# Attention pooling of 64 rows a core: three spread groups of 16 rows and one turned block instead of two and two

## The diff under test

- 48 rows are spread in three groups of 4 quads; the last 16 rows are turned in two groups of 2 quads. `x_tok` is half as large.
- The matmuls for the row of w2 and for the bias stand behind pair 0 (before: behind pair 2), and the bias has its place in `s_bank` instead of `w_banks`. VectorE computes `wx` and the first dot weights before it builds quad 3.
- `dots(0)` follows the constants as one piece; before, quad 4 stood between its halves. `relu_dots` takes a range of quads as `x_dots` did.
- The turned exponentials go to `h_bank[0]`, the late sums to `h_bank[1]` and `h_bank[2]`, and those of the last group to `s_bank` and `h_bank[0]`.
- The hidden values of the very last row go to `s_bank`, and VectorE instead of ScalarE does its relu.
- On VectorE, the mask and maximum of group 3 stand in the middle of the weighted sums of half 4; the product for `y` comes after the last relu. The exponentials stand at new places among ScalarE's relus.
- On GpSimd, quad 6 is built before the mask is scaled.

```diff
@@ -18,8 +18,8 @@
 
 
 
-GROUP_QUADS = [4, 4, 2, 2, 2, 2]
-SPREAD_GROUPS = 2
+GROUP_QUADS = [4, 4, 4, 2, 2]
+SPREAD_GROUPS = 3
 BLOCKS = QUADS // PLACES
 BLOCK_ROWS = PLACES * QUAD
 GROUPS = len(GROUP_QUADS)
...
@@ -126,8 +125,8 @@
 
 
 
-        w2_row_ps, bias_ps, const_ps = (w_banks[:, 2, 0:H], w_banks[:, 2, H:H + ROWS],
-                                        w_banks[:, 2, H + ROWS:H + ROWS + BLOCKS])
+        w2_row_ps, const_ps = w_banks[:, 2, 0:H], w_banks[:, 2, H:H + BLOCKS]
+        bias_ps = s_bank[:, TOKENS:TOKENS + ROWS]
         w1a_ps = w_banks[:, QUAD - 1, 0:H]
 
         def of(name):
@@ -154,6 +153,12 @@
                 return w_banks[:, pair - H_BANKS, :]
             return h_bank[(pair if pair < H_BANKS else pair - EARLY_PAIRS) % H_BANKS]
 
+        def hidden_of(row):
+            pair, i = divmod(row, PAIR)
+            if row == ROWS - 1:
+                return s_bank[:, 0:TOKENS]
+            return hidden_bank(pair)[:, i * TOKENS:(i + 1) * TOKENS]
+
         def dot_weights(row):
 
             return x_weights[:, row * USED:(row + 1) * USED]
@@ -170,14 +175,17 @@
 
         def turned_ps(k):
 
-            return w_banks[0:PART_TOKENS, k % 2, 0:CHUNKS * HALF * QUAD].rearrange("p (c n) -> p c n", c=CHUNKS)
+            at = (k - SPREAD_GROUPS) * 256
+            return h_bank[0][0:PART_TOKENS, at:at + CHUNKS * HALF * QUAD].rearrange("p (c n) -> p c n", c=CHUNKS)
 
         def summed_ps(k, r):
 
-            return h_bank[r][:, 0:D_ONE] if k == GROUPS - 1 else w_banks[:, 2 + r, 0:D_ONE]
+            if k < GROUPS - 1:
+                return h_bank[1 + r][:, 0:D_ONE]
+            return (s_bank, h_bank[0])[r][:, 0:D_ONE]
 
         x_loaded = [sem(f"x_loaded{i}") for i in range(len(X_CHUNKS))]
-        x_tok_loaded = [sem(f"x_tok_loaded{i}") for i in range(2)]
+        x_tok_loaded = sem("x_tok_loaded")
         first_loaded, second_loaded, w2_row_loaded, mask_loaded = (
             sem("first_loaded"), sem("second_loaded"), sem("w2_row_loaded"), sem("mask_loaded"))
         zeros_set, ones_set, columns_zeroed, scores_cleared = (
...
@@ -256,9 +265,9 @@
                                     w2_lin[:, :].unsqueeze(2).to_broadcast([P, PLACES, PARTS]), ALU.subtract
                                     ).then_inc(w2_placed, 1)
             build_w(POOL_QUADS[1])
+            build_w(POOL_QUADS[2])
             pool.wait_ge(mask_loaded, 16)
             mask_low_for(0)
-            build_w(POOL_QUADS[2])
             pool.wait_ge(const_ready, 1)
             mask_add_for(0)
             build_w(POOL_QUADS[3])
...
@@ -319,34 +327,30 @@
             act.wait_ge(bias_summed, 1)
             nc.scalar.activation(bias[:, 0:ROWS], bias_ps, ACT.Identity, bias=of("b1")).then_inc(bias_ready, 1)
             act.wait_ge(bias_ready, 1)
-            for quad in range(0, 5):
+            for quad in range(0, 4):
                 relus(quad)
             exps_of(0)
-            for quad in range(5, 9):
+            for quad in range(4, 8):
                 relus(quad)
             exps_of(1)
-            for quad in range(9, 12):
+            for quad in range(8, 12):
                 relus(quad)
             exps_of(2)
             relus(12)
             relus(13)
             exps_of(3)
             relus(14)
+            relus(15)
             exps_of(4)
-            relus(15)
-            exps_of(5)
-            scale_rows(4)
+            scale_rows(3)
 
 
         @block.vector
         def _(dve):
-            def build_row(row, w1a):
-                nc.vector.scalar_tensor_tensor(w_eff[:, row, :], of("w1c"), of("cand")[:, row:row + 1], w1a,
-                                               ALU.mult, ALU.add).then_inc(built, 1)
-
             def build_w(quad):
                 for row in range(quad * QUAD, (quad + 1) * QUAD):
-                    build_row(row, w1a_ps)
+                    nc.vector.scalar_tensor_tensor(w_eff[:, row, :], of("w1c"), of("cand")[:, row:row + 1], w1a_ps,
+                                                   ALU.mult, ALU.add).then_inc(built, 1)
 
             def dot_weights_of(j):
                 block_x = x_weights[:, j * BLOCK_ROWS * USED:(j + 1) * BLOCK_ROWS * USED + PLACES]
@@ -375,14 +379,20 @@
                 nc.vector.scalar_tensor_tensor(kept, upper_halves(less[:, :]), of("less_middle"), less[:, :], ALU.mult,
                                                ALU.add).then_inc(parts_ready, 1)
 
-            def weighted_sums(half):
+            def invert_totals(half):
                 k, start = HALVES[half]
                 dve.wait_ge(spread, (half + 1) * HALF * QUAD)
                 rows = rows_of_half(k, start)
-                places = w_banks[:, :, 0:HALF * W_HALF].rearrange("p g (r t) -> p r g t", t=W_HALF)
                 nc.vector.reciprocal(inv_total[:, rows].rearrange("p (r g) -> p r g", g=QUAD),
-                                     places[:, :, :, TOKENS]).then_inc(totals_read, 1)
-                for g in range(QUAD):
+                                     spread_places()[:, :, :, TOKENS]).then_inc(totals_read, 1)
+
+            def spread_places():
+                return w_banks[:, :, 0:HALF * W_HALF].rearrange("p g (r t) -> p r g t", t=W_HALF)
+
+            def weighted_sums(half, quadrants=range(QUAD)):
+                k, start = HALVES[half]
+                places = spread_places()
+                for g in quadrants:
                     for r in range(HALF):
                         row = row_of(k, start + r, g)
                         done = nc.vector.tensor_tensor_reduce(
@@ -411,15 +421,11 @@
             nc.vector.memset(s_bank[:, 0:TOKENS], 0.0).then_inc(scores_cleared, 1)
             nc.vector.memset(const_ps, 0.0).then_inc(scores_cleared, 1)
             dve.wait_ge(first_loaded, 16)
-            build_row(0, of("w1a"))
             dve.wait_ge(w1a_copied, 1)
-            for row in range(1, QUAD):
-                build_row(row, w1a_ps)
+            build_w(0)
             build_w(1)
-            build_w(3)
             dve.wait_ge(second_loaded, 16)
             dve.wait_ge(w2_row_summed, 1)
-            dve.wait_ge(bias_ready, 1)
             for i, part in enumerate(("w1a", "w1c")):
                 nc.vector.tensor_tensor_reduce(wx_product[:, i, :], w2_row_ps, of(part), scale=of("a"), scalar=0.0,
                                                op0=ALU.mult, op1=ALU.add, accum_out=wx[:, i:i + 1]
@@ -427,47 +433,43 @@
             dve.wait_ge(columns_zeroed, 2)
             dve.wait_ge(wx_ready, 2)
             dot_weights_of(0)
+            build_w(3)
+            dve.wait_ge(bias_ready, 1)
             for part in range(PARTS):
                 nc.vector.tensor_copy(bias_of_place[:, :, :, part * PLACES:(part + 1) * PLACES],
                                       bias[:, :].rearrange("p (j r g) -> p j g r", r=PLACES, g=QUAD)
                                       ).then_inc(bias_placed, 1)
             build_w(5)
-            dve.wait_ge(const_summed, 1)
-            nc.vector.tensor_scalar(row_const[:, :], const_ps, of("b2"), None, ALU.add).then_inc(const_ready, 1)
             for j in range(1, BLOCKS):
                 dot_weights_of(j)
             build_w(8)
+            dve.wait_ge(const_summed, 1)
+            nc.vector.tensor_scalar(row_const[:, :], const_ps, of("b2"), None, ALU.add).then_inc(const_ready, 1)
             build_w(12)
-            mask_and_max(0)
-            cut(0)
-            weighted_sums(0)
-            weighted_sums(1)
-            mask_and_max(1)
-            cut(1)
-            weighted_sums(2)
-            mask_and_max(2)
-            weighted_sums(3)
+            for k in range(SPREAD_GROUPS):
+                mask_and_max(k)
+                cut(k)
+                invert_totals(2 * k)
+                weighted_sums(2 * k, range(0, 2))
+                if k == SPREAD_GROUPS - 1:
+                    mask_and_max(3)
+                weighted_sums(2 * k, range(2, QUAD))
+                invert_totals(2 * k + 1)
+                weighted_sums(2 * k + 1)
+            copy_turned(3)
+            dve.wait_ge(last_h_ready, 1)
+            nc.vector.tensor_scalar(relu[:, ROWS - 1, :], hidden_of(ROWS - 1), bias[:, ROWS - 1:ROWS], 0.0, ALU.add,
+                                    ALU.max).then_inc(last_relu_ready, 1)
             dve.wait_ge(weights_used, len(HALVES) * QUAD)
             dve.wait_ge(totals_read, len(HALVES))
             nc.vector.tensor_tensor(y[:, :], weighted[:, :], inv_total[:, :], ALU.mult).then_inc(y_ready, 1)
-            mask_and_max(3)
-            copy_turned(2)
             mask_and_max(4)
-            copy_turned(3)
-            for k in (2, 3):
-                for r in range(GROUP_QUADS[k]):
-                    invert(k, r)
-                for r in range(GROUP_QUADS[k]):
-                    scale_rows(k, r)
-                if k == 2:
-                    copy_turned(4)
-            mask_and_max(5)
+            for r in range(GROUP_QUADS[3]):
+                invert(3, r)
```

(124 more changed lines are left out.)

## What the kernel has to compute

```python
att_input = jnp.concatenate([transformer_out, cand_exp, transformer_out * cand_exp], axis=-1)
h = att_input @ W1 + b1                     # W1 is (3*128, 128)
h = jnp.where(h >= 0, h, a * h)
scores = (h @ W2 + b2)[..., 0]
scores = jnp.where(mask, scores, -jnp.inf)
weights = jax.nn.softmax(scores, axis=-1)
return jnp.einsum('bt,btd->bd', weights, transformer_out)   # (512, 200, 128)
```

## The kernel as it stood

| | |
|---|---|
| median of 3 runs | 55.48 us (55.3 to 56.93) |
| profiled execution, its own time | 55.47 us |
| its span on the slowest core | 53.7 us (cores 52.9 to 53.7) |
| TensorE matmuls busy | 48.4 us, 90% |
| VectorE busy | 29.8 us, 55% |
| ScalarE busy | 26.5 us, 49% |
| GpSimd busy | 27.5 us, 51% |
| granted TensorE clock, the eight cores | 0.981 to 1.0 |
| chain of waits: TensorE, DMA, VectorE, issue | 67%, 11%, 7%, 6% |
| mean over the span from HBM | 197 GB/s |

### Profiler output for the unedited kernel

The page is one execution under the profiler, slowest core; times in us unless marked ns, Lnnn a source line. Parts: engine busy times, 40 slices in busy tenths (PEclk is TensorE's granted clock), DMA queues, the critical chain, the costliest instruction groups (busy, mean ns, idle before and its releaser), DMA issues.

```text
span 53.7 us, 1591 instructions; the slowest of 8 cores (52.9 to 53.7 us)
## 1 busy us (share of the span) xinstructions
PE 48.4 (90%) x606; PEld 36.0 (67%) x606; DVE 29.8 (55%) x143; ACT 26.5 (49%) x77; POOL 27.5 (51%) x36
## 2 busy tenths in 40 slices
PE   3999679999999998999999999999999999998800
PEld 1334446988976695995669659956995968755600
DVE  3049960296699657794975589139801464104340
ACT  0370000599959099598009932990795300736100
POOL 6139459506999998999899899920000000000000
PEclk9999999999999999999999999999999999999999
DMA  0596999999999998999778788888632100000000
GB/s 0 131 176 110 258 306 292 276 266 318 329 386 348 317 334 324 362 359 287 216 217 294 279 279 246 246 263 266 230 85 59 33 7 15 0 3 0 13 2 3
DMA packets 3229, 10.65 MB, mean 198 GB/s; under 512 B 453, under 2 KB 1494, under 8 KB 2966
## 3 DMA queue, kind: packets, MB, share of 16 engines
q1 hardware_dynamic: 2932, 10.31, 62.0%
q10 hardware_dynamic: 290, 0.24, 2.4%
HBM read 10.52 MB, written 0.03 MB: 197 GB/s over the span
## 4 chain that ended last, share of the span: by engine, by line
PE 67%; DMA 11%; DVE 7%; issue 6%; SPq 2%; ACT 2%; DVEq 0%
PE h_bank L489 32%; DMA x<-x_in 11%; PE s_bank L526 11%; PE s_bank L536 9%; PE w_banks L593 4%; PE w_banks L574 3%; PE w_banks L489 3%; DVE less L372 3%; SPq L211 2%; PE w_banks L561 2%; DVE neg_score L364 1%; DVE y_turned L406 1%; PE h_bank L593 1%; ACT exps L299 1%; ACT exps L303 1%
## 5 line engine op out<-in xcount | busy, mean ns | idle before, releaser
L286 ACT ACTIVATE relu<-h_bank,bias 128x200 f32<-128x200 f32 x60 | 20.6, 437 | 8.1 <-PE h_bank L489 8.1
L489 PE MATMUL h_bank<-x,w_eff 128*128 128x200 f32 x120 | 23.4, 344 | 0.9 <-DMA x<-x_in 0.8
L489 PEld LDWEIGHTS h_bank<-x,w_eff 128*128 128x128 f32 x120 | 20.3, 192 | 4.2 <-issue 2.6
L242 POOL TENSOR_TENSOR w_eff<-w_eff,first 128x512 f32<-128x512 f32 x10 | 12.8, 1278 | 0.8
L238 POOL TENSOR_TENSOR w_eff<-first 128x512 f32<-128x512 f32 x10 | 10.4, 1039 | 2.0 <-DMA first<-first_in 2.0
L388 DVE CUSTOM_DVE_ANT_0 product<-w_banks,x 128x200 f32<-128x200 f32 x32 | 9.3, 355 | 0.0
L526 PE MATMUL s_bank<-x,x_weights 128*12 128x200 f32 x128 | 6.8, 334 | 0.0
L536 PE MATMUL s_bank<-relu,relu_weights 128*12 128x200 f32 x128 | 6.7, 333 | 0.0
L344 DVE SCALAR_TENSOR_TENSOR w_eff<-first,w_banks 128x128 f32<-128x128 f32 x23 | 6.2, 335 | 0.0
L601 PE MATMUL h_bank<-zeros 128*128 128x512 bf16 x10 | 4.4, 631 | 0.9 <-DVE zeros L409 0.9
L536 PEld LDWEIGHTS s_bank<-relu,relu_weights 128*12 128x12 f32 x128 | 3.4, 93 | 2.3 <-ACT relu L286 0.4
(11 more groups left out here) (47 smaller groups left out, 33.6 us busy)
## 6 DMA issues: line engine op xcount, KB each, us to landing
x_tok<-x_tok_in SPq DMA_DIRECT2D x4, 884.0 KB
x<-x_in SPq DMA_DIRECT2D x2, 1600.0 KB, 18.2
x<-x_in SPq DMA_DIRECT2D x4, 400.0 KB, 8.7
x<-x_in SPq DMA_DIRECT2D x1, 800.0 KB, 11.2
x<-x_in SPq DMA_DIRECT2D x3, 200.0 KB, 5.9
x<-x_in SPq DMA_DIRECT2D x2, 100.0 KB, 2.9
first<-first_in ACTq DMA_DIRECT2D x1, 160.0 KB, 2.7
mask<-mask_in SPq DMA_DIRECT2D x1, 100.0 KB, 8.4
```

The source lines that it names most:

```text
L242: nc.gpsimd.tensor_tensor(w_eff[:, rows, :], w_eff[:, rows, :], of("w1a").unsqueeze(1).to_broadcast([P, QUAD, H]), ALU.add).then_inc(pool_ ...
L286: done = nc.scalar.activation(relu[:, row, :], hidden_bank(pair)[:, i * TOKENS:(i + 1) * TOKENS], ACT.Relu, bias=bias[:, row:row + 1])
L489: done = nc.tensor.matmul(hidden_bank(pair)[:, i * TOKENS:(i + 1) * TOKENS], w_eff[:, row, :], x[:, row, :], start=True, stop=True)
```

## Measured

Run time went down by 1.6%.

| | before | after |
|---|---|---|
| median | 55.46 us (55.3 to 56.93, 4 runs) | 54.71 us (54.44 to 54.95, 4 runs) |
| ratio | | 0.9843, 95% interval 0.9802 to 0.9884 |
| span of the profiled execution, slowest core | 53.7 us | 52.6 us |
| median span of its eight cores | 53.35 us | 52.3 us |
| TensorE / VectorE busy | 48.4 / 29.8 us | 45.1 / 34.3 us |

The kernel became 1.6% faster, less than the 4.3% that were forecast and outside the range. Over the executions above, the changed kernel has 52.6 us there (median of 32).

A forecast was written before the change was run, and what follows sets the result against it. TensorE, busy 90% of the span, was taken to bound the kernel. Terms -0.8 - 2.35 + 0.15 + 1.4 - 0.6 were put at about -2.2 to -2.5 us, giving 53.1 us, range 52.2 to 54.3.

The forecast's parts named there:

- the gain at the front: Start of the kernel: moving the matmuls for w2's row and the bias behind pair 0 gains near 0.8 us.
- the cut of the exponentials: VectorE's operations between a group's maximum and its spread: no term in the sum; late only in the 56.3 us slower case.
- what sets the gain: Groups on TensorE: two sums at 1.02 us and two turns at 0.45 go, two spreads at 0.29 come; net 2.35 us less.
- The 16 more weighted sums: VectorE: 16 added weighted sums at 0.29 us each.
- what VectorE gives back at the end: Late stretch: TensorE waits for VectorE, 0.15 us before spread half 5 and about 1.4 us before the last scores.
- 1.4 us of idle TensorE before the last scores: End: the last row's relu stands behind eight sums, a reciprocal and a copy on VectorE; TensorE idles about 1.4 us.
- 0.15 us before the last spread: Spread half 5 must wait for the last sums of half 4, about 0.15 us.
- 0.6 us of old waits: Stretch up to the last scores: old waits of some 0.6 us go away.

## Review

### Why the prediction was wrong

The time fell from 55.46 to 54.71 us, ratio 0.9843 (0.9802 to 0.9884), where 53.1 us were forecast. The direction and the main source were right. Two steps failed: the gain at the front was put at 0.8 us and was 0.35 us or less, and the cut of the exponentials was given no term and took 0.59 us more.

**Right: what sets the gain.** TensorE bounds the kernel, and one half of the turned rows' work left it for less work: two stretches of turned sums at about 1.02 us and two turns at 0.45 us went, two spreads at 0.29 us came, 2.35 us less by the rows before. In the profiled executions TensorE's turned sums fell from 4.3 to 2.3 us and its turns from 2.0 to 1.0, and its spreads rose from 1.4 to 2.4, a net 2.0 us. Its whole busy time fell by more, from 48.4 to 45.1 us, as the same matmuls stand there with slightly shorter times. That less work is left for TensorE is the main cause of the gain that was measured: the whole of it lies behind the third spread (1.29 us there, -0.24 us ahead of it). It is read from the traces; no run changed the grouping alone. The 16 more weighted sums cost VectorE 4.7 us, nearly all of it beside TensorE's work.

**Right: what VectorE gives back at the end.** The forecast was 1.4 us of idle TensorE before the last scores, and 0.15 us before the last spread. The profile shows 1.27 us, and 0.24 us (the last spread takes 0.60 us where others take 0.36). With the last row's relu moved between the weighted sums, and nothing else changed, the wait fell to 0.34 us, and the span of the cores at full clock (a granted clock of 0.975 or more) from 52.6 to 51.8 us. So about a third of what the regrouping saved was lost to one instruction's place in VectorE's order. The whole stretch behind the third spread gained 1.29 us, where the terms for it (2.35 less 0.15 and 1.4, plus 0.6 us of old waits) sum to 1.4; the term of 0.6 us was not measured by itself.

**Wrong: the front gained 0.8 us.** The step assumed that once the matmuls for w2's row and the bias lie in idle time, all behind them moves forward. The first maximum came only 0.35 us earlier (18.20 to 16.30 us in the median of the cores, of which 1.55 us is a quad that was moved behind it), and only 0.20 us of that is there when TensorE has done the first four quads. TensorE ran ahead of x: on five of eight cores it waited 0.2 to 0.8 us near 10 us for the transfer of the next rows, and on two of the other three it had already waited over 1 us for the transfer `second`, which the bias matmul reads. With these two matmuls put back behind pair 2, the span at full clock was 52.5 us against 52.5 to 52.6, no difference; with GpSimd held during the cuts in both kernels, the first maximum came 0.36 us later and the span was 0.3 to 0.4 us longer. So the step is worth about half of its 0.77 us, and in the kernel as it stands less.

**Wrong: the cut of the exponentials was taken to last as before.** The prediction gave it no term. Between the first maximum and the first spread it took 2.66 us before and 2.99 after, and from the first to the third spread 9.23 and 9.49 us. The two VectorE operations of a cut read two operands from SBUF and stood still behind GpSimd's long products and sums, 1.08 and 1.31 us instead of 0.43 each on the slowest core. Before the change the same collision hit only the first of the two (0.69 to 1.37 us in the first group, 0.51 to 0.97 in the second, then 0.43): when the second ran, GpSimd was at the short mask operations or between builds. On the slowest core before, the chain of waits already ran through this cut and TensorE waited 0.16 us for it, so there was no slack to take up more. The change shifted both engines' schedules and took quad 6's build ahead of the mask, and two long operations met the first cut; which of these shifts moved the phase most was not tested. With GpSimd held until each of the first two cuts was done, their operations took 0.43 us on every core, and the span at full clock fell from 52.6 to 51.8 us. The held work then met the third cut, whose first operation took 0.94 to 0.97 us, but there TensorE did not wait for it.

This agrees with the Trainium skill, "SBUF — State Buffer", section "Who interferes with whom": there a VectorE instruction with two SBUF inputs contends with a GpSimd instruction that reads SBUF, and one with at most one SBUF input, outside the modes that use two ports, does not. The weighted sums and VectorE's builds, which take one of their two large inputs from PSUM, kept 0.36 and 0.34 us beside the same GpSimd operations. One reading does not fit: beside GpSimd's scaling of the mask (0.36 us, from SBUF) the cut's second operation kept its 0.43 us in the kernel before.

**The sum.** The forecast's terms add to 2.2 us (its 53.1 us takes 2.4); 1.05 us of median span came. Of the missing 1.15 us, 0.45 us is the front up to the first maximum (0.8 forecast, 0.35 come), 0.33 and 0.26 us are the first and the second cut, and 0.1 us the late stretch. The largest single loss against the work saved was foreseen (the 1.3 us at the end); the largest unforeseen one is the meeting of VectorE and GpSimd. With that meeting and the late relu both taken away the span at full clock was 50.9 us, 1.7 us below the changed kernel, and each alone gave 0.8 us.

### What to carry to other kernels

When a change shifts an engine's schedule, ask not only what waits for it but what it will run beside: here the same 0.43 us operation cost up to 1.4 us by the phase of another engine's work, and two semaphore waits on an engine with slack were worth as much as a third of the TensorE work that the change saved. Work that is held back must land somewhere else: here it met the third cut, where nothing waited. Work moved into idle time gains only up to the next arrival behind it; look for the next transfer before counting the whole. An instruction that another engine waits for should stand where its input is ready, not at the end of a run of work that nobody waits for.

### What the runs showed of the hardware

In the kernel before, VectorE's first build had both matrices in SBUF and was issued at 3.48 us; it took 1.23 us beside a GpSimd product from 3.53 to 4.57 us, against 0.34 us for the same build with `w1a` in PSUM. The change takes `w1a` from PSUM for all rows; its first eight builds take 2.16 us together, beside GpSimd too. The kernel before, core 1:

```profile
3.48 1.23 DVE L344 SCALAR_TENSOR_TENSOR w_eff<-first 128x128 f32<-128x128 f32 x1 [2.19 <-DMA first<-first_in]
3.53 1.04 POOL L238 TENSOR_TENSOR w_eff<-first 128x512 f32<-128x512 f32 x1 [1.98 <-DMA first<-first_in]
```

Copies and scalings on VectorE that read only one SBUF tile and write another were stretched too: the three copies of the bias took 0.46 us together in the kernel before, with GpSimd idle, and 1.55 us in the changed one, beside its builds. The first scaling of the dot weights took 0.33 us before and 0.84 us after, on the slowest cores. Nothing waited for the copies there.
